# The first head group's keys and queries projected straight into the score rows of a gated cross-attention block

### What does this kernel compute?

```python
def reference(x, ctx_768, g_xattn, g_ffn, ...):     # x 1x2048x256, ctx_768 1x1601x192
    # 16 heads of 16; k has 1601 rows
    q = layernorm(x) @ Wq.T + bq
    k = ctx_768 @ Wk.T + bk
    v = ctx_768 @ Wv.T + bv
    attn = softmax(einsum('bihd,bjhd->bhij', q, k) / 4)
    x = x + tanh(g_xattn[0]) * (einsum('bhij,bjhd->bihd', attn, v) @ Wo.T + bo)
    # gated feed-forward, 704 wide, with fake-quantized activations and weights
    x = x + tanh(g_ffn[0]) * ffn(layernorm(x))
    return x
```

### Which lines change?

Weights of the queries and keys of group 0 are laid out on the host (`_pair_columns`: each head's 16 columns three times over, so that a projection puts out the rows of `KS` and `QS` directly; the columns 62 and 63 of a half are zero in the weights and 1 in the keys' bias). Tiles "K" and "Q" project with them, ScalarE evicts a tile rounded into its rows, and VectorE overwrites one run of each half with the low part (`low`). Group 0's keys, and its queries of the first block, no longer go by DRAM; tiles "k" and "q" of the same channels are still projected, now after the chunks have begun, for the heads of group 1. The context is loaded in four pieces, and the order of loads, fills, statistics and issue of the DMA changes with it. Chunks go by column block first, and projections stand between pairs of chunks. GpSimd does the low parts (`cut`) of all tiles "k" and "q" and three of the four normalisations. The order of the high and low runs in `KS` and `QS` changes for all groups (the loads and stores follow it; those lines, and the declarations of semaphores, are left out here).

```diff
@@ -48,13 +48,14 @@
-K_PART = [0, 1, 0]
-Q_RUNS = [1, 2]
+K_PART = [0, 0, 1]
+Q_RUNS = [2, 1]
+Q_LO, K_LO = 0, 2 * HD
 PSLOTS = 4
...
-WARM, WARM_LOAD, WARM_X, WARM_H, WARM_D = 14, 54, 44, 22, 24
+WARM, WARM_X, WARM_H, WARM_D = 10, 44, 22, 24
 LAG = 2
@@ -71,7 +72,7 @@
 PAIRS = GH // 2
-CHUNKS = [([(p, t)], r) for p in range(PAIRS) for t in range(QT) for r in range(MAIN)]
+CHUNKS = [([(p, t)], r) for r in range(MAIN) for p in range(PAIRS) for t in range(QT)]
 CHUNKS += [([(p, t) for t in range(QT)], MAIN) for p in range(PAIRS)]
...
@@ -258,22 +269,29 @@
-        START = [("k", 0, 0), ("t", 0, 0), ("t", 1, 0), ("k", 0, 1), ("q", 0, 0), ("k", 0, 2), ("k", 0, 3)]
+        START = [("K", 0, 0), ("K", 1, 0), ("K", 0, 1), ("K", 1, 1), ("t", 0, 0), ("t", 1, 0), ("K", 0, 2), ("K", 1, 2), ("Q", 0, 0), ("Q", 1, 0)]
         FIRST = len(START)
-        LATER = [("q", 1, 0)] + [("k", 1, c) for c in range(4)]
+        LATER = [("K", 0, 3), ("K", 1, 3)]
+        LATER += [("k", 0, c) for c in range(4)] + [("q", 0, 0)]
+        LATER += [("k", 1, c) for c in range(4)] + [("q", 1, 0)]
         for n in range(1, NB):
...
         SB = 4
-        HOST = 5
         at = {e: i for i, e in enumerate(START)}
+        STATS = at["k", 1, 0]
+        SENT = len([e for e in LATER[:len(LATER + VALUES) * NCH // (NCH + EARLY)] if e[0] in "kq"]) - 1
         PARTED = [e for e in START if e[0] in "kq"]
         part_at = {e: i for i, e in enumerate(PARTED)}
+        DIRECT = [e for e in START if e[0] in "KQ"]
+        direct_at = {e: i for i, e in enumerate(DIRECT)}
+        first_row = lambda e: HALF if e in (("k", 0, 0), ("k", 0, 1), ("k", 0, 2), ("k", 0, 3), ("q", 0, 0)) else 0
         stored_by = lambda r, n: sum(16 if PARTED[i][0] == "k" else 32 for i in range(r, n, PSLOTS))
-        width = lambda e: KCH[e[2]][1] if e[0] == "k" else QB
+        width = lambda e: KCH[e[2]][1] if e[0] in "kK" else QB
@@ -302,12 +320,28 @@
         def _(sp):
...
+            def load_ctx(c):
+                c0, w = KCH[c]
+                sp.dma_start(ctxa[:, c0:c0 + w], ctxT[0:CC, c0:c0 + w]).then_inc(ctx_in[c], 16)
+                sp.dma_start(ctxb[0:CC, c0:c0 + w], ctxT[CC:DC, c0:c0 + w]).then_inc(ctx_in[c], 16)
+            def load_x(n):
                 sp.dma_start(x_sb[:, 4 * n:4 * n + 4, :], x[512 * n:512 * n + 512, :].rearrange("(t p) d -> p t d", p=P)).then_inc(x_in[n], 16)
+            load_ctx(0)
+            load_x(0)
+            load_ctx(1)
+            sp.dma_start(wqp_sb[:, :, :], WqP.rearrange("(a p) m -> p a m", p=P)).then_inc(wqp_in, 16)
+            load_ctx(2)
+            load_ctx(3)
+            load_x(1)
...
             sp.dma_start(wva[:, :], WvT[0:CC, :]).then_inc(wv_in, 16)
...
@@ -363,24 +399,27 @@
-            q0 = part_at[("q", 0, 0)]
-            for i in range(HOST):
+            first, second = part_at["q", 0, 0] + 1, part_at["q", 1, 0] + 1
+            for i in range(first):
                 parts_to_dram(i)
-            all_in_dram(q0 + 1, q0)
-            sp.wait_ge(consts, 6)
-            load_q(0, 0)
-            all_in_dram(HOST)
-            load_k(0)
+            all_in_dram(first)
+            sp.wait_ge(zeros_in, 2)
             load_q(0, 1)
-            sp.wait_ge(consts, 9)
+            sp.wait_ge(ones_in, 2)
             load_k(1)
-            for i in range(HOST, len(PARTED)):
+            for i in range(first, second):
+                parts_to_dram(i)
+            all_in_dram(second)
+            for g in (2, 3):
+                load_q(0, g)
+                sp.wait_ge(ones_in, 2 * g)
+                load_k(g)
+            for i in range(second, SENT):
                 parts_to_dram(i)
             shift(0, 0)
+            for i in range(SENT, len(PARTED)):
+                parts_to_dram(i)
             all_in_dram(len(PARTED))
-            for g in (2, 3):
-                load_q(0, g)
-                load_k(g)
...
@@ -445,24 +484,47 @@
             const(3, pool.memset(eps_sb[:, :], EPS))
-            const(4, pool.memset(ctxb[CC:CC + 1, :], 1.0))
-            pool.memset(QS[32:HALF, :, :, :], 0.0)
-            const(5, pool.memset(QS[HALF + 32:P, :, :, :], 0.0))
-            pool.memset(KS[32:HALF, 0:PAIRS, :], 1.0)
-            const(6, pool.memset(KS[HALF + 32:P, 0:PAIRS, :], 1.0))
...
-            for i in range(HOST, len(PARTED)):
+            def ones_rows(g):
+                pool.memset(KS[32:HALF, PAIRS * g:PAIRS * g + PAIRS, :], 1.0).then_inc(ones_in, 1)
+                pool.memset(KS[HALF + 32:P, PAIRS * g:PAIRS * g + PAIRS, :], 1.0).then_inc(ones_in, 1)
+                pool.wait_ge(ones_in, 2 * g)
+            def cut(i):
...
+            def normalise(n):
+                pool.wait_ge(rstd_ready, n + 1)
+                for t in range(4 * n, 4 * n + 4):
+                    pool.tensor_scalar(xn[:, t, :], x_sb[:, t, :], mv[:, t, 0:1], rstd[:, t:t + 1], ALU.subtract, ALU.mult).then_inc(xn_ready, 1)
+            ones_rows(1)
+            pool.wait_ge(xn_ready, 4)
+            ones_rows(2)
+            const(4, pool.memset(ctxb[CC:CC + 1, :], 1.0))
+            first, second = part_at["q", 0, 0] + 1, part_at["q", 1, 0] + 1
+            for i in range(first):
+                cut(i)
+            normalise(1)
+            for i in range(first, second):
+                cut(i)
+                if i == first:
+                    pool.wait_ge(parts_done, i + 1)
+                    ones_rows(3)
+            normalise(2)
+            normalise(3)
+            const(5, pool.memset(V[:, :, :, HD:2 * HD], 1.0))
+            for i in range(second, len(PARTED)):
+                cut(i)
+            const(6, pool.tensor_copy(identb[:, :], ident[:, :]))
+            pool.memset(R[:, :], 1.0)
+            pool.memset(magic[:, :], MAGIC)
+            const(7, pool.memset(unmagic[:, :], QMAX + 1 - MAGIC))
...
@@ -544,22 +606,23 @@
         def _(act):
...
+            for a in range(2):
+                act.dma_start(wkp_sb[:, a, :], WkP[CC * a:CC * a + CC, :]).then_inc(wkp_in, 16)
+            act.dma_start(bp_sb[:, :, :], bP).then_inc(bp_in, 16)
...
+            act.activation(col(DUMMY), eps_sb[:, 0:1], ACT.Sqrt).then_inc(table_in, 1)
             for i, e in enumerate(START):
...
                 src = PS[:, i % SB, :]
-                if i == 0:
+                if i == 2:
                     sqrt_var(0)
-                if i == FIRST:
+                if i == STATS:
                     for n in range(1, 4):
@@ -570,6 +633,12 @@
                     act.activation(xnT[:, m, QB * c:QB * c + QB], src, ACT.Identity).then_inc(evac, 1)
+                elif kind in "KQ":
+                    w = width(e)
+                    if i == 0:
+                        act.wait_ge(bp_in, 16)
+                    dst = KS[:, m, KCH[c][0]:KCH[c][0] + w] if kind == "K" else QS[:, 0, m, :]
+                    act.activation(dst.bitcast(F32R), src[:, 0:w], ACT.Identity, bias=bp_sb[:, "QK".index(kind), m:m + 1]).then_inc(evac, 1)
                 elif kind == "v":
...
@@ -682,9 +751,24 @@
                     pe.wait_ge(evac, i - SB + 1)
-                if kind == "k":
+                    if START[i - SB] in DIRECT:
+                        pe.wait_ge(low_done, direct_at[START[i - SB]] + 1)
+                if kind == "K":
+                    if m == 0:
+                        pe.wait_ge(ctx_in[c], 32)
                     if i == 0:
-                        pe.wait_ge(ctx_in, 32)
+                        pe.wait_ge(wkp_in, 32)
+                    c0, w = KCH[c]
+                    pe.matmul(dst[:, 0:w], wkp_sb[:, 0, P * m:P * m + P], ctxa[:, c0:c0 + w], start=True, stop=False)
+                    mm = pe.matmul(dst[:, 0:w], wkp_sb[:, 1, P * m:P * m + P], ctxb[0:CC, c0:c0 + w], start=False, stop=True)
+                elif kind == "Q":
+                    if m == 0:
+                        pe.wait_ge(wqp_in, 16)
+                        pe.wait_ge(evac, at[("t", 1, c)] + 1)
+                    for a in range(HALVES):
+                        mm = pe.matmul(dst[:, :], wqp_sb[:, a, P * m:P * m + P], xnT[:, a, QB * c:QB * c + QB], start=(a == 0), stop=(a == 1))
+                elif kind == "k":
+                    if c == 0 and m == 0:
                         pe.wait_ge(wk_in, 32)
@@ -720,13 +804,18 @@
                 start_tile(i)
-            keep_warm(WARM_LOAD, 7)
...
                 tiles, r = CHUNKS[c]
-                if c == 0:
+                if g == 0:
+                    if c == 0 and b:
+                        pe.wait_ge(q_in[0], 64 * b)
+                    if b == 0:
+                        pe.wait_ge(low_done, len(DIRECT) if r > 1 else max(direct_at["Q", tiles[0][0], 0], direct_at["K", 1, r + 1]) + 1)
+                elif c == 0:
                     pe.wait_ge(k_in[g], 96)
@@ -780,14 +869,15 @@
-            for chunks, tiles, at0 in (([(0, 0, c) for c in range(NCH)], LATER, FIRST),
-                                       ([(0, 1, c) for c in range(EARLY)], VALUES, FIRST + len(LATER))):
```

(104 more changed lines are left out.)

### What does the profiler show before the change?

The page is one execution under the profiler, slowest core; times in us unless marked ns, Lnnn a source line. Parts: engine busy times, 40 slices in busy tenths (PEclk is TensorE's granted clock), DMA queues, the critical chain, the costliest instruction groups (busy, mean ns, idle before and its releaser), DMA issues.

```text
span 720.1 us, 14751 instructions
## 1 busy us (share of the span) xinstructions
PE 686.4 (95%) x5986; PEld 313.0 (43%) x5986; DVE 614.0 (85%) x789; ACT 536.7 (75%) x974; POOL 132.4 (18%) x120
## 2 busy tenths in 40 slices
PE   5958999999999999999999999999999999999987
PEld 4823453443434343434434343434334344448474
DVE  5658677899999999998999999999989995579787
ACT  1414337888888888888888888888888886663975
POOL 9913373000000000000000000000000012200755
PEclk7979998999999999999999999999999999999998
DMA  9694359001010001000010101011000001000003
GB/s 258 168 135 154 107 136 164 25 9 28 10 33 10 26 10 31 20 17 23 27 26 10 33 11 25 10 32 23 15 16 10 5 10 50 9 2 1 0 2 117
DMA packets 27262, 32.33 MB, mean 45 GB/s; under 512 B 11997, under 2 KB 18910, under 8 KB 27194
## 3 DMA queue, kind: packets, MB, share of 16 engines
q1 hardware_dynamic: 26122, 29.02, 17.3%
q0 software_dynamic: 560, 2.16, 1.1%
q10 hardware_dynamic: 512, 0.20, 0.2%
HBM read 20.37 MB, written 10.08 MB: 42 GB/s over the span
## 4 chain that ended last, share of the span: by engine, by line
PE 85%; DVE 6%; ACT 5%; DMA 3%; issue 1%; SPq 0%; DVEq 0%; ACTq 0%
PE PS L764 33%; PE PS L752 25%; PE PS L738 14%; PE PS L704 3%; PE PS L822 2%; DVE mx L985 1%; DMA KS<-k_scr 1%; PE PS L717 1%; ACT U L593 1%; PE PS L911 1%; ACT probs L604 1%; PE PS L710 1%; ACT V L652 1%; DVE xn L942 1%; PE PS L690 1%
## 5 line engine op out<-in xcount | busy, mean ns | idle before, releaser
L604 ACT ACTIVATE probs<-PS 128x512 f32<-128x512 f32 (+1 forms) x832 | 448.2, 597 | 78.5 <-PE PS L752 65.8
L985 DVE TENSOR_REDUCE mx<-PS 128x2 f32<-128x1024 f32 x384 | 460.9, 1221 | 40.4 <-PE PS L738 37.2
L764 PE MATMUL PS<-probs,V 128*32 128x256 f32 (+1 forms) x3328 | 263.6, 392 | 0.0
L752 PE MATMUL PS<-QS,KS 64*128 64x512 f32 (+1 forms) x832 | 219.9, 493 | 6.6 <-ACT probs L604 6.2
L738 PE MATMUL PS<-KS,QS 62*128 62x512 f32 (+1 forms) x1024 | 180.0, 369 | 10.9 <-DMA KS<-k_scr 7.3
L752 PEld LDWEIGHTS PS<-QS,KS 64*128 64x128 f32 (+1 forms) x832 | 83.9, 179 | 181.7 <-ACT probs L604 160.5
L764 PEld LDWEIGHTS PS<-probs,V 128*32 128x32 f32 (+1 forms) x3328 | 67.3, 108 | 134.9 <-ACT probs L604 112.9
L738 PEld LDWEIGHTS PS<-KS,QS 62*128 62x128 f32 x1024 | 95.9, 189 | 26.9 <-DVE mx L985 9.9
L517 POOL TENSOR_TENSOR big<-U,R 128x512 f32<-128x512 f32 x15 | 19.2, 1279 | 467.7 <-DMA R<-r_scr 467.7
L717 PE MATMUL PS<-ident 128*128 128x128 f32 x316 | 38.4, 285 | 1.8 <-POOL ident L445 1.8
L717 PEld LDWEIGHTS PS<-ident 128*128 128x128 f32 x316 | 38.0, 201 | 2.6 <-POOL ident L445 1.8
(11 more groups left out here) (151 smaller groups left out, 397.0 us busy)
## 6 DMA issues: line engine op xcount, KB each, us to landing
KS<-k_scr SPq DMA_DIRECT2D x24, 200.1 KB, 10.0
q_scr<-probs SPq DMA_DIRECT2D x16, 256.0 KB
QS<-q_scr SPq DMA_DIRECT2D x32, 128.0 KB, 2.9
k_scr<-probs SPq DMA_DIRECT2D x6, 400.0 KB
x_sb<-in_x SPq DMA_DIRECT2D x4, 512.0 KB, 10.4
QS<-q_scr SPq DMA_DIRECT2D x32, 64.0 KB, 2.3
out<-xn SPq DMA_DIRECT2D x16, 128.0 KB, 1.7
R<-r_scr SPq DMA_DIRECT2D x60, 32.0 KB, 1.8
```

The costliest lines, as they stand in the source:

```text
L604: act.activation(probs[0:r, (KT * g + kt) % PRING, j, :], PS[0:r, (GH * q + j) % SCR, :], ACT.Exp, scale=SCALE).then_inc(exp_done, 1)
L752: pe.matmul(PS[0:r, i % SCR, :], KR[r0:r0 + HALF, PAIRS * g + p, P * kt:P * kt + r], QR[r0:r0 + HALF, g, p, :], start=True, stop=True).the ...
L764: mm = pe.matmul(PS[32 * j:32 * j + 32, SCR, c0:c0 + QB // 2], V[0:r, kt, GH * g + j, :], probs[0:r, (KT * g + kt) % PRING, j, c0:c0 + QB ...
L985: dve.tensor_reduce(top[:, p, :, t], PS[:, bank:bank + 2, :], AX.X, ALU.max).then_inc(mx_reduced, 1)
```

### What were the times without the change?

| what | value |
| --- | --- |
| time, median of 3 | 722.25 us (721.75 to 727.75) |
| profiled execution, its own time | 721.93 us |
| its span | 720.1 us |
| busy: TensorE (PE) | 686.4 us (95%) |
| busy: VectorE (DVE) | 614.0 us (85%) |
| busy: ScalarE (ACT) | 536.7 us (75%) |
| busy: GpSimd (POOL) | 132.4 us (18%) |
| DMA traffic | 32.33 MB, mean 45 GB/s |

### What was predicted before the run?

TensorE, almost gapless once all groups run, keeps its work; the opening changes. Loop start: 24 + 61 + 13.5 - 8 = 90 us, with waits 98 to 100, 6 to 8 us earlier; forecast 715 us, range 705 to 725.

### Did it help?

The edit cost 3.2% of the run time.

| | before | changed |
| --- | --- | --- |
| time, median | 725.0 us (721.75 to 727.98) | 747.37 us (745.66 to 751.5) |
| ratio to the kernel before | | 1.0325, 95% interval 1.0279 to 1.0372 |
| span of the profiled execution | 720.1 us | 744.7 us |

What follows compares the result with a forecast made beforehand.

Steps and rivals of the forecast that it cites:

- The first score product at 22 to 25 us, some 20 us earlier: Opening: without group 0's DRAM round trip, VectorE is the serial engine and the first score product starts at 22 to 25 us.
- Seven more projection tiles, 13.5 us of TensorE: Chunk phase: six more key tiles at 1.85 us and one query tile at 2.36 us add 13.5 us of TensorE.
- About 8 us come back: Chunk phase of 61.2 us: pairing spreads the tiles, where three back-to-back reductions held the chain 3.50 us several times; saves 8 us.
- New waits of 8 to 12 us: Opening: one queue issues later groups' loads ahead of stores emptying four part buffers; ScalarE, then TensorE, wait 8 to 12 us.
- the strongest way to lose: Groups 2 and 3's loads delay last query tiles, value tiles trail, TensorE's clock falls; loop near 114 us, 730 us; slower 0.10.
- TensorE's clock at full speed behind the waits: Value tiles before the main loop: the sum put no cost on a fallen clock, which only the losing case of 730 us named.

### Why was the prediction wrong?

The prediction forecast 715 us (705 to 725) for the kernel whose first group's keys and queries skip DRAM; it takes 747.4 us against 725.0 us. Its sum had the main loop start near 98 to 100 us; the loop starts at 130.9 us. Its steps, one by one:

- **The first score product at 22 to 25 us, some 20 us earlier: nearly held.** It starts at 26.6 us instead of 44.5 us, 17.9 us earlier.
- **Seven more projection tiles, 13.5 us of TensorE: held.** From the first score product to the main loop the key tiles took 20.0 us instead of 7.1 us and the query tiles 17.2 us instead of 17.0 us: 13.1 us more.
- **About 8 us come back, since tiles between pairs of chunks fill the gaps left by VectorE's reductions: failed.** Reductions of 3.5 us stood in the chain of the kernel before, but TensorE was idle for only 4.0 us in that whole stretch of 61.2 us. A link of the chain on another engine is no idle time of TensorE, which worked off tiles beside it. No more than 4.0 us could come back. Idle time grew instead, to 11.1 us even in the best run, with the loads of all later groups put behind the stores that they held up.
- **New waits of 8 to 12 us, since one queue issues loads ahead of the stores that empty the part buffers: the mechanism was right, its size was not.** This is the step that failed most. There are two such waits, TensorE is idle for 10.9 us ahead of query projections and for 10.6 us ahead of the value tiles, and in all its idle time rose by 23.4 us, from 4.0 to 27.4 us. The sum priced about one of them. The other, the wait of the last query tiles for a store behind the loads of groups 2 and 3, was told as the strongest way to lose, at 730 us, with one chance in ten for any loss. The forecast's own figures spoke for it: it had the loads of one group take about 10 us to land, and two groups stood ahead of that store. The first wait isn't the queue's alone: 4.2 of its 12.6 us passed before the store was issued, while GpSimd, which now normalises, had not yet made what was to be stored.
- **TensorE's clock at full speed behind the waits: failed.** The sum holds nothing for a fallen clock; only the way to lose names one. The twelve full value tiles took 24.7 us of TensorE instead of 15.5 us, most of them at a granted clock of 0.50.

**The main cause** is the order of one DMA queue. The loads of groups 2 and 3 are issued from 75.0 us, the query stores from 84.3 us, and the one that has to empty the next buffer goes out at 84.9 us and lands 17.8 us later. ScalarE can't evict the next query tile into its part buffer for 16.9 us. The value tiles queue behind that tile, so TensorE is idle from 93.5 to 104.1 us. Its granted clock falls from 1.00 to 0.50 meanwhile and stays there until 138 us, so two chunks with two value tiles take 4.86 us. With these loads, and the wait ahead of them, put behind all stores, and nothing else changed, the kernel took 727.3 us, 1.0037 times the kernel before (1.0001 to 1.0074) instead of 1.0325. With only group 2's loads ahead it took 730.0 us. No run tells whether the store waited for its turn behind the loads or shared the DMA engines with them.

The fallen clock is a part of this cause, not another one. With the wait left as it is and TensorE kept busy through it by 36 small products of the identity, two chunks with two value tiles took 2.6 to 2.7 us, the value tiles ended 10.5 us earlier, and the kernel took 739.0 us.

**Why the early start gains nothing even with the queue mended.** With the loads of groups 2 and 3 behind all stores, and those of group 1 behind the stores of the keys of heads 8 to 15, the kernel took 725.2 us, 1.0014 times the kernel before (0.9983 to 1.0045). The first score product comes 18.8 us earlier (25.70 against 44.54 us), TensorE works 14.4 us longer from there to the loop and idles 7.1 us longer, so the loop starts 2.7 us later (108.44 against 105.74 us). The round trip through DRAM was removed for group 0 alone, and its projection is done twice: once for its own rows and once more, in the same tiles of 128 channels, for group 1. Some of the 14.4 us is the clock of that execution, 0.57 from 26 to 46 us: its key tiles took 24.0 us of TensorE, against 20.0 us in the changed kernel, where the clock was 0.83 there. Of the idle time, 4.8 us stands ahead of transposes that wait for GpSimd's normalisation, and 4.8 us ahead of query projections. GpSimd makes the low halves of the query tiles only after its normalisations and the fill of `V`, so a query store goes out at 84.1 us and holds ScalarE up for 4.3 us. What moving this work back to VectorE, or the low halves forward, would bring was not tried. Last, the first exponentials of the loop wait 1.7 us for the last query store, which the change issues only after the maxima have gone to DRAM and come back.

The Trainium skill's page "DMA: Bandwidth & Descriptors", section "Queues, rings and completion order", states that on each DMA engine descriptors are consumed in ring order. The trace agrees with it: a query store landed 17.8 us after its issue right behind the loads of two groups, 6.6 us some 5 us behind the loads of one, and 4.7 us with none right ahead. It doesn't tell this from transfers that merely share the DMA engines.

The Trainium skill's page "TensorE: Matmul & The Clock Gate", section "Part 1: The HAM clock gate", says that "the default state is throttled, and activity releases the throttle". The first half is seen here: the clock was 0.50 at the end of the idle time. The second comes late here, as far as the profile's busy time is activity: the clock was 0.50 from 104 to 138 us with TensorE busy for 33.1 of 34.0 us, and 1.00 from 140 us on.

### What carries over to other kernels?

When a load that nobody needs yet is issued earlier, look at what is issued behind it in the same queue: if a store there empties a small ring of buffers, the whole chain of engines behind that ring waits for the load (16.9 us here). Price each such wait by the time that the loads ahead take to land, and set it against the work that is ready in between; what goes beyond that is lost (10.6 us of TensorE here), with the fallen clock on top. And read what can be won back from the idle time of the engine that sets the end (4.0 us here), not from other engines' links in the chain.

### What did the runs show of the hardware?

TensorE's granted clock fell to 0.50 in 10.6 us without work and then stayed there while the engine was busy for 33.1 of 34.0 us (104 to 138 us); from 140 us on it was 1.00. With small products in the wait it was 1.00 at the same tiles.

GpSimd took 4.85 us for one block's normalisation (four tiles of 128x256, the chain's row at 53.79 us), VectorE 1.39 us for the same block's size at 12.76 us of the changed kernel. In the kernel before, VectorE took 7.41 us for it while GpSimd's fills ran beside it.

The granted clock between 26 and 46 us differed between profiled executions, 0.57 with the loads of groups 2 and 3 last and 0.83 in the changed kernel and with the 36 products, though neither edit acts there. The runs don't tell why.
